# Attention's PSUM banks divided anew: three for scores, four for maxima, one head per exponential

### Which function is being tuned?

```python
term1 = jnp.einsum('bhqd,bhkd->bhqk', Q, K)
term2 = jnp.einsum('bhqd,kd->bhqk', Q, r)
term3 = jnp.einsum('hd,bhkd->bhk', u, K)[:, :, None, :]
term4 = jnp.einsum('hd,kd->hk', v, r)[None, :, None, :]
scores = (term1 + term3 + _rel_shift(term2 + term4)) / jnp.sqrt(dk)
attn = jax.nn.softmax(scores, axis=-1)
out = jnp.einsum('bhqk,bhkd->bqhd', attn, V).reshape(B, S, H * dv)
```

### Which lines change?

Score tiles are now of one head, in a ring of three banks; the maximum tiles have four banks; each exponential covers 512 columns and one head. The semaphore `exped` counts heads instead of pairs, GpSimd waits for both heads of a pair, and the list of weights has four entries of half the size for the scores of a step.

```diff
--- before.py
+++ after.py
@@ -361,8 +361,10 @@
         PARTS = 2
         KEPT = 2 * PARTS + 2 * QT
         DIAG = STEPS - QT
-        TILES = 2 * STEPS
-        NM = 3
+        TILES = QUAD * STEPS
+        NS = 3
+        NM = 4
+        assert TILES % NS == 0
         LEAD, TURN_LAG, OUT_AT = 25, 5, 4
         assert (NMAX + LEAD) % NM == (SLOTS - 1) % NM
         NP = 4
@@ -379,7 +381,7 @@
         nmaxT = sb("nmaxT", [QUAD * QT, 2, P], F16)
         summed = sb("summed", [P, CH], F32)
         rsum = sb("rsum", [P, QT, QUAD], F32)
-        sc_ps = ctx.enter_context(nc.psum_tensor("sc_ps", [P, 2, 2, CH], F32))
+        sc_ps = ctx.enter_context(nc.psum_tensor("sc_ps", [P, NS, CH], F32))
         mx_ps = ctx.enter_context(nc.psum_tensor("mx_ps", [P, NM, CH], F32))
         acc = ctx.enter_context(nc.psum_tensor("acc", [P, CH], F32))
 
@@ -545,29 +547,27 @@
                                                 start=(n == 0), stop=(n == 2), skip_group_check=True)
                 last.then_inc(slot_full, 1)
 
-            def score_tile(c, step, pair, buf):
+            def score_tile(c, step, h):
 
                 t = key_block(c, step)
-                for j in range(2):
-                    h = 2 * pair + j
-                    out = sc_ps[:, buf, j, :]
-                    q = lambda cls, a, b: qop[0:BIG_ROWS, c, cls, h, a:b]
-                    k = lambda kt: kexp[0:BIG_ROWS, h, kt * P:(kt + 1) * P]
-                    if step >= PARTS:
-                        split = min(max(t - c * QT, 0), QT) * P
-                        if t >= (c + 1) * QT:
-                            split = CH
-                        if split:
-                            last = nc.tensor.matmul(out[:, 0:split], k(t), q(HIGH, 0, split), start=True,
-                                                    stop=True, skip_group_check=True)
-                        if split < CH:
-                            last = nc.tensor.matmul(out[:, split:CH], k(t), q(LOW, split, CH), start=True,
-                                                    stop=True, skip_group_check=True)
-                    else:
-                        cls = HIGH if step == 0 else SUP
-                        for n in range(QT):
-                            last = nc.tensor.matmul(out[:, n * P:(n + 1) * P], k(c * QT + n), q(cls, n * P, (n + 1) * P),
-                                                    start=(n == 0), stop=(n == QT - 1), skip_group_check=True)
+                out = sc_ps[:, (QUAD * step + h) % NS, :]
+                q = lambda cls, a, b: qop[0:BIG_ROWS, c, cls, h, a:b]
+                k = lambda kt: kexp[0:BIG_ROWS, h, kt * P:(kt + 1) * P]
+                if step >= PARTS:
+                    split = min(max(t - c * QT, 0), QT) * P
+                    if t >= (c + 1) * QT:
+                        split = CH
+                    if split:
+                        last = nc.tensor.matmul(out[:, 0:split], k(t), q(HIGH, 0, split), start=True,
+                                                stop=True, skip_group_check=True)
+                    if split < CH:
+                        last = nc.tensor.matmul(out[:, split:CH], k(t), q(LOW, split, CH), start=True,
+                                                stop=True, skip_group_check=True)
+                else:
+                    cls = HIGH if step == 0 else SUP
+                    for n in range(QT):
+                        last = nc.tensor.matmul(out[:, n * P:(n + 1) * P], k(c * QT + n), q(cls, n * P, (n + 1) * P),
+                                                start=(n == 0), stop=(n == QT - 1), skip_group_check=True)
                 last.then_inc(scores, 1)
 
             def values(c, step):
@@ -581,8 +581,9 @@
             def take_bank(n, pos, last):
 
 
-                strict = pos == 0 and last != "before"
-                pe.wait_ge(slot_free, number(n, pos, last) + (NM if strict else 1))
+
+                over = 0 if last == "before" else NM - 1 if last and n == NIT * NCH - 1 else 2
+                pe.wait_ge(slot_free, number(n, pos, last) + 1 + (over if pos < 2 else 0))
                 return mx_ps[:, pos % NM, :]
 
             def needs_q(it, c):
@@ -616,9 +617,9 @@
                 pe.wait_ge(m_in[c], (it + 1) * 16 * 3)
                 if c == 0:
                     pe.wait_ge(kexp_in[0], (it + 1) * 16 * 4)
-                for pair in range(2):
-                    pe.wait_ge(exped, n * TILES + pair + 1)
-                    score_tile(c, 0, pair, pair)
+                for h in range(QUAD):
+                    pe.wait_ge(exped, n * TILES + h + 1)
+                    score_tile(c, 0, h)
 
 
             pe.wait_ge(kmax_set, 16 * 3)
@@ -630,7 +631,7 @@
 
             WEIGHTS = []
             for t in range(1, STEPS + 1):
-                WEIGHTS += 2 * [8 if t < STEPS else 4] + [10 if t <= PARTS else 16 if t < STEPS else 0]
+                WEIGHTS += QUAD * [4 if t < STEPS else 2] + [10 if t <= PARTS else 16 if t < STEPS else 0]
 
             def turn(it, last):
                 for c in range(NCH):
@@ -642,11 +643,11 @@
 
                     def pace(t, part):
 
-                        due = min(len(seq), SLOTS * sum(WEIGHTS[:3 * (t - 1) + part]) // sum(WEIGHTS))
+                        due = min(len(seq), SLOTS * sum(WEIGHTS[:5 * (t - 1) + part]) // sum(WEIGHTS))
                         if not more:
                             due = len(seq) if t >= 2 else 0
                         while done[0] < due:
-                            if seq[done[0]] == "output" and (t, part) < (1, 3):
+                            if seq[done[0]] == "output" and (t, part) < (1, 5):
                                 return
                             emit(it, c, n, done[0], seq[done[0]], last)
                             done[0] += 1
@@ -656,22 +657,22 @@
                             kt = key_block(c, t)
                             if c == 0 and t >= PARTS and kt % 4 == 0 and kt:
                                 pe.wait_ge(kexp_in[kt // 4], (it + 1) * 16 * 4)
-                            for pair in range(2):
-                                pe.wait_ge(exped, n * TILES + (2 * t + pair) - 2 + 1 + 2)
-                                score_tile(c, t, pair, pair)
-                                pace(t, pair + 1)
+                            for h in range(QUAD):
+                                pe.wait_ge(exped, n * TILES + (QUAD * t + h) - NS + 1 + NS)
+                                score_tile(c, t, h)
+                                pace(t, h + 1)
                         elif more:
                             first_scores(nit, nc_, n + 1)
-                            pace(t, 2)
+                            pace(t, 4)
                         if t == PARTS + 1:
                             pe.wait_ge(evacuated, n + 2)
                         if t > DIAG:
                             pe.wait_ge(joined, (n * QT + (t - DIAG)) * 2 + 2)
                         else:
-                            pe.wait_ge(exped, n * TILES + 2 * t + 2)
+                            pe.wait_ge(exped, n * TILES + QUAD * t + NS)
                         if t > PARTS:
                             values(c, t - 1)
-                        pace(t, 3)
+                        pace(t, 5)
 
             with pe.Fori(0, NIT - 1) as it:
                 turn(it, False)
@@ -685,7 +686,7 @@
 
         @block.scalar
         def _(act):
-            act.sem_inc(exped, 2)
+            act.sem_inc(exped, NS)
             load_kmax(act, 0, 0)
             load_sinusoids(act, d, kmax, kmax_set)
             act.wait_ge(q_in[0], 16 * q_total[0])
@@ -695,19 +696,20 @@
                 load_kexp(act, 0, s)
 
             def exp_step(c, n, t):
-                for pair in range(2):
-                    act.wait_ge(scores, n * TILES + 2 * t + pair + 1)
+                for h in range(QUAD):
+                    pair, j = divmod(h, 2)
+                    act.wait_ge(scores, n * TILES + QUAD * t + h + 1)
                     if t < PARTS:
-                        into = joint[:, (c + t) % 2, pair]
-                        if pair == 0 and t == 0:
+                        into = joint[:, (c + t) % 2, pair, j]
+                        if h == 0 and t == 0:
                             act.wait_ge(parted, n * 2 + 2)
-                        elif pair == 0:
+                        elif h == 0:
                             act.wait_ge(joined, n * QT * 2 + 2)
                     else:
-                        into = prob[:, (2 * t + pair) % NP]
-                        if pair == 0:
+                        into = prob[:, (2 * t + pair) % NP, j]
+                        if h == 0:
                             act.wait_ge(pv_done, n * KT + t - 1)
-                    nc.scalar.activation(into, sc_ps[:, pair, :, :], ACT.Exp, scale=SCALE).then_inc(exped, 1)
+                    nc.scalar.activation(into, sc_ps[:, (QUAD * t + h) % NS, :], ACT.Exp, scale=SCALE).then_inc(exped, 1)
 
             for t in range(PARTS):
```

(6 more changed lines are left out.)

### What does the profiler show before the change?

The page is one execution under the profiler, slowest core; times in us unless marked ns, Lnnn a source line. Parts: engine busy times, 40 slices in busy tenths (PEclk is TensorE's granted clock), DMA queues, the critical chain, the costliest instruction groups (busy, mean ns, idle before and its releaser), DMA issues. The chain is left out here.

```text
span 2734.9 us, 59197 instructions
## 1 busy us (share of the span) xinstructions
PE 2390.0 (87%) x18056; PEld 1256.4 (46%) x18056; DVE 2022.8 (74%) x4449; ACT 1472.1 (54%) x1981; POOL 1037.7 (38%) x1295
## 2 busy tenths in 40 slices
PE   5729999999999999999999999997801999999991
PEld 2313333333334334333333433332701888888881
DVE  4539998998998998998998999990640566565555
ACT  3412666666666666666666666666210444444443
POOL 5624243234234234224324323323247253222374
PEclk9855999999999999999999999999955999999995
DMA  8999212002012011011111101000143222221154
GB/s 214 220 163 332 84 28 58 16 28 58 16 28 58 16 28 52 22 27 47 27 27 41 33 25 39 23 1 23 49 156 139 79 84 84 78 80 40 34 91 136
DMA packets 184093, 190.29 MB, mean 70 GB/s; under 512 B 37528, under 2 KB 165528, under 8 KB 183704
## 3 DMA queue, kind: packets, MB, share of 16 engines
q1 hardware_dynamic: 151240, 116.37, 17.2%
q0 software_dynamic: 15696, 41.02, 4.7%
q10 hardware_dynamic: 16896, 29.63, 3.6%
HBM read 115.65 MB, written 70.90 MB: 68 GB/s over the span
## 5 line engine op out<-in xcount | busy, mean ns | idle before, releaser
L766 DVE TENSOR_REDUCE part<-mx_ps 128x1 f32<-128x512 f32 (+1 forms) x2048 | 1240.3, 651 | 125.7 <-PE mx_ps L539 99.9
L710 ACT ACTIVATE prob<-sc_ps 128x1024 f32<-128x1024 f32 x1024 | 992.0, 1021 | 464.5 <-PE sc_ps L564 275.8
L539 PE MATMUL mx_ps<-kmax,qop 96*128 96x512 f16 (+3 forms) x2400 | 709.6, 348 | 51.9 <-DMA qop<-scratch_qs 47.9
L576 PE MATMUL acc<-prob,vals 128*32 128x512 f32 x4096 | 545.5, 605 | 6.0 <-POOL prob L837 6.0
L809 POOL TENSOR_SCALAR_AFFINE_SELECT prob<-prob 128x256 f32<-128x256 f32 x256 | 104.6, 408 | 1006.6 <-ACT prob L710 1006.6
L539 PEld LDWEIGHTS mx_ps<-kmax,qop 96*128 96x128 f16 x2400 | 209.4, 97 | 595.1 <-DVE part L766 331.2
L1369 PE MATMUL gu<-xh,half 128*128 128x256 f16 (+1 forms) x3744 | 391.0, 259 | 5.8 <-DVE xh L1473 5.8
L564 PE MATMUL sc_ps<-qop,kexp 97*128 97x512 f16 (+3 forms) x1280 | 360.3, 347 | 4.0 <-ACT joint L710 0.8
L1369 PEld LDWEIGHTS gu<-xh,half 128*128 128x128 f16 x3744 | 329.2, 98 | 42.8 <-issue 8.7
L561 PE MATMUL sc_ps<-qop,kexp 97*128 97x512 f16 (+3 forms) x1152 | 328.0, 348 | 3.9 <-ACT prob L710 3.1
L1422 ACT ACTIVATE act_out<-gu,ball 128x256 f32<-128x256 f32 (+1 forms) x312 | 139.5, 447 | 299.8 <-PE gu L1369 298.6
(11 more groups left out here) (152 smaller groups left out, 2050.7 us busy)
## 6 DMA issues: line engine op xcount, KB each, us to landing
qop<-scratch_qs SPq DMA_DIRECT2D x480, 64.0 KB, 2.3
raw<-in_w ACTq DMA_DIRECT2D x16, 1024.0 KB, 10.6
scratch_xs<-zero POOLq DMA_DIRECT2D x23, 528.0 KB, 13.9
scratch_ys<-zero POOLq DMA_DIRECT2D x22, 512.0 KB, 34.4
xin<-scratch_xs SPq DMA_DIRECT2D x41, 256.0 KB, 2.7
scratch_qs<-stg SPq DMA_DIRECT2D x16, 512.0 KB, 6.8
scratch_vs<-vst SPq DMA_DIRECT2D x32, 256.0 KB, 7.5
raw<-in_wg ACTq DMA_DIRECT2D x8, 1024.0 KB, 5.1
```

The costliest lines, as they stand in the source:

```text
L539: last = nc.tensor.matmul(bank[:, col:col + width], q(cls), kmax[0:NSPLIT, h, run[0] * P:run[0] * P + width], start=True, stop=True, skip_ ...
L576: last = nc.tensor.matmul(acc[32 * h:32 * h + 32, :], vals[:, key_block(c, step), h, :], prob[:, (2 * step + h // 2) % NP, h % 2, :], star ...
L710: nc.scalar.activation(into, sc_ps[:, pair, :, :], ACT.Exp, scale=SCALE).then_inc(exped, 1)
L766: nc.vector.reduce_max(into, mx_ps[:, pos % NM, 0:width], AX).then_inc(slot_free, 1)
```

### What were the times without the change?

| | us |
|---|---|
| median of 3 runs | 2,737.75 |
| lowest, highest | 2,734.47, 2,745.13 |
| the profiled execution's own time | 2,736.75 |
| its span in the profile | 2,734.9 |
| busy: TensorE | 2,390.0 (87%) |
| busy: VectorE | 2,022.8 (74%) |
| busy: ScalarE | 1,472.1 (54%) |
| busy: GpSimd | 1,037.7 (38%) |

### What happened to the run time?

The kernel now needs 2.0% more time.

The changed kernel takes 2,794.78 us (median of 4 runs, 2,791.62 to 2,794.95) against 2,740.03 us before in the same comparison: a ratio of 1.0198, 95% interval 1.0175 to 1.022. It is 55 us slower.

What follows compares the result with a forecast made beforehand. It took TensorE and VectorE, both near full, to bound attention: a step of 3.05 to 3.07 us, TensorE's 2.84 us plus its wait, against 3.08 us gave about 10 us less: 2,728 us, range 2,670 to 2,790 us.

Steps and rivals of the forecast that it cites:

- TensorE and VectorE are both nearly full: Attention turns: in 400 us TensorE is busy 391.94 us and VectorE 363.48 us, against ScalarE's 266.92 us.
- a quiet step takes 2.96 us: Middle of an attention turn: 2.96 us from one masked maximum to the next, VectorE without a gap.
- tile 3 would start 1.23 us after tile 0: Score tiles of one step: 0.49 us to exponential 0, 0.64 us of exponential, 0.1 us of release.
- the stand would be 0.23 us a step: TensorE ahead of score tile 3: reaches it after 1.0 us of other work, then waits 0.23 us.
- a step becomes 3.05 to 3.07 us: Attention step: TensorE's own 2.84 us of work plus its wait ahead of tile 3.
- hardly under 3.08: about 10 us less in all: Whole kernel: new step of 3.05 to 3.07 us against an average 3.08 us, saving about 10 us.
- nothing else would change but a few tenths of a microsecond in the two steps without values: ScalarE may cost a few tenths of a microsecond in two steps without values; nothing outside attention moves.
- the fourth bank is worth at most 65 us: Maximum tiles: one more held during the values; VectorE's floor of 2.96 us a step allows 65 us at best.
- ScalarE's longer work would hardly count: Attention steps: ScalarE goes from 1.94 to about 2.4 us, under the pace except in two steps without values.
- The strongest way to the other side: Release or exponential 0.1 us longer, or one maximum tile between: 0.35 us stand, 2,795 us; slower by over 0.5%: 0.36.
- the 0.46 us predicted: ScalarE per attention step, exponentials halved to 512 columns: from 1.94 us to about 2.4 us.

### Why was the prediction wrong?

The main cause of the measured outcome is the ring of three score tiles. A step writes four tiles, so in a ring of three score tile 3 of a step may start only when exponential 0 of the same step has freed its bank. TensorE stands there in nearly every step: these waits come to 2.73 us in a turn of 18 steps, against 0.06 us before. Two kernels that differ in nothing but this ring (exponentials of one head and three banks for maxima in both) took 2,744.04 us with four score tiles and 2,815.34 us with three. The changed kernel with maximum tiles moved in front of tile 3, and nothing else altered, took 2,744.57 us instead of 2,794.78 us.

The loss has three parts, worked out from the starts of the score matmuls: 30 us in steps 4 to 17 of the 32 turns, 15 us in the first four steps of the turns without a loop return, and 16.5 us at the six returns of the loop; about 4 us were gained before the first turn's end. The third part goes with TensorE's clock: at the six returns about 495 matmuls kept the array busy 78.0 us at a mean granted clock of 0.75, against 63.5 us at 0.87 before. What keeps the clock low there is not shown.

The steps of the prediction, one by one:

- That TensorE and VectorE are both nearly full, and that a quiet step takes 2.96 us: right. Before, 2.95 us; with the stand filled by maximum tiles, 2.96 us.
- That tile 3 would start 1.23 us after tile 0: the mechanism was right and the size a little high. It is 1.14 to 1.16 us in all steps from 4 to 16: 0.49 us to the start of the exponential, as predicted, 0.60 us of exponential for 0.64, and 0.05 us of release for 0.1. On the first part, the Trainium skill, page "TensorE: Matmul & The Clock Gate", section "Single matmul latency", states (398 + N)/2.4 ns for a matmul at full clock, 379 ns at 512 columns; the trace agrees with 0.38 us. On the second, the Trainium skill's page "ScalarE: Activation LUTs", section "What ACT_TABLE_LOAD costs", states 186 ns and 0.833 ns an element for an ACTIVATE with immediate scale and bias, which by estimate is 0.61 us at 512 columns. The trace agrees: the 512-column exponential, whose row names no operand for a bias, measured 0.609 us on average. The 0.64 us came from a row that did not fit: its 447 ns are the mean of two shapes of another activation, with a second operand (`ball`), 474 ns at 256 columns and 368 ns at 128.
- That the stand would be 0.23 us a step: the waits ahead of tile 3 are 2.73 us a turn, 0.15 us a step. The maximum tiles between are uneven: in the quiet steps with two of them the stand is 0.06 us, in those with a single tile about 0.3 us (0.28 and 0.32 us), and among the first scores of a turn, where none lies between, 0.49 us.
- That a step becomes 3.05 to 3.07 us, from 2.84 us of TensorE's own work and the stand: nearly right for the quiet step, which is 3.02 us, but by two misses that cancel. The stand is 0.06 us and not 0.23, and the own work is 3.02 - 0.06 = 2.96 us and not 2.84: a quiet step holds five maximum tiles at 0.22 us each, where the sum took an average of 4.7 at 0.2 us. With five tiles TensorE had no slack in a quiet step, so even a stand of 0.06 us lengthens it.
- The step that failed is the next one, that this is "hardly under 3.08: about 10 us less in all". The 3.08 us were the length of a whole turn, 52.0 us, over 16.9 steps by weight, and so held the turn's first scores, its output and the return of the loop. The new length was modelled for an undisturbed step and held against that average. The like of it before was the undisturbed step: 41.65/14 = 2.98 us over steps 4 to 17, against 42.59/14 = 3.04 us after. That is 0.94 us a turn lost, 30 us in 32 turns, where the prediction had 10 us gained.
- That nothing else would change but a few tenths of a microsecond in the two steps without values: the first four steps of a turn became 0.59 us longer (9.20 to 9.79 us), mostly the stand of 0.49 us among the first scores. At the six returns of the loop they grew from 82.4 to 98.9 us in sum. Neither term was in the sum.
- Averaging over the steps also took for granted that a step with less to do stays shorter. Before, the step with one maximum tile fewer took 2.74 us; in the changed kernel it takes 3.02 us like the others, since the way from tile 0 over its exponential to tile 3, the values and the next tile 0 is the same. The tile saved only lengthens the stand, from 0.06 to 0.28 us.
- That the fourth bank is worth at most 65 us: no run exceeds it. It was worth 20 to 24 us beside the stand (2,815.34 to 2,794.78 us, from two comparisons) and 51 us once the stand was filled (2,795.48 to 2,744.57 us).
- That ScalarE's longer work would hardly count: right. With four score tiles in the ring and exponentials of 512 columns the ratio to before was 1.0024, at most 9 us by its interval.

The strongest way to the other side that the prediction named gave the measured time, 2,795 us, but by a stand of 0.35 us in every step, which only the steps with a single maximum tile between came near; over a turn the stand averaged 0.15 us. That this number was met is luck.

### What carries over to other kernels?

In a ring of buffers between two engines, count the distance in items: with three banks and four tiles to a step the fourth waits for the first of its own step, and that way (matmul, start of the consumer, its whole duration, release) took 1.14 to 1.16 us here in every step from 4 to 16. Either keep one more buffer, or put enough independent work between the two that they start that far apart anyway, with buffers to hold it: with only three banks for the maximum tiles the moved tiles made TensorE wait for VectorE instead, and the kernel took 2,795.48 us for 2,744.57 us. And when a new step length comes from a model of the undisturbed step, compare it with the undisturbed step of the profile, never with a turn divided by its steps; a wait inside each step also takes away the gain that light steps had given.

### What did the runs show of the hardware that was not expected?

Exponentials of 512 columns ran closer together than one alone suggests: each lasts 0.59 to 0.62 us, but four in a row end 2.06 us after the first start, 0.48 to 0.49 us from start to start. Two of 1,024 columns took 1.94 us. Halving them costs 0.12 us in four heads, not the 0.46 us predicted.

At the returns of the loop the clock can fall. In the changed kernel, the stretch after one of them:

```profile
676.00:680.00 4.00, 2.51 (x29) 1.26 (x27) 2.95 (x6) 2.07 (x4) 3.03 (x4) 1.00 0.03 6
680.00:684.00 4.00, 2.86 (x20) 2.25 (x21) 0.78 (x2) 2.02 (x4) 0.87 (x1) 0.56 0.46 134
684.00:688.00 4.00, 3.67 (x14) 1.98 (x13) 2.35 (x5) 1.71 (x5) 3.92 (x4) 0.50 0.55 134
688.00:692.40 4.40, 4.40 (x22) 1.50 (x20) 3.07 (x6) 2.79 (x6) 2.03 (x1) 0.69 0.37 97
```

and the same return in the kernel before:

```profile
666.00:670.00 4.00, 2.37 (x29) 1.29 (x27) 2.97 (x6) 1.94 (x2) 3.11 (x5) 1.00 0.07 21
670.00:674.00 4.00, 3.03 (x29) 2.08 (x30) 2.27 (x4) 1.94 (x2) 1.34 (x3) 1.00 0.52 145
674.00:679.20 5.20, 3.69 (x26) 1.32 (x25) 3.57 (x9) 3.77 (x4) 5.20 (x3) 1.00 0.56 138
```

TensorE was busy 2.51 and 2.86 us in two stretches of 4 us, and the granted clock fell to 0.50, that is 1.2 GHz, where it stayed while the engine was busy again; before, it was busy 2.37 and 3.03 us and kept 2.4 GHz. The kernel before lost its clock after other returns, the next one among them:

```profile
878.60:883.60 5.00, 5.00 (x28) 3.58 (x29) 2.54 (x4) 2.05 (x2) 2.66 (x3) 0.50 0.58 150
```

The first four steps of the six turns after a return, in sum (from the windows between the starts of their score tiles; all kernels do some 495 matmuls there):

```
                                        us   PE busy   mean clock
before                                82.4      63.5         0.87
ring of 4, 3 banks for maxima         83.0      65.7         0.86
ring of 3, 3 banks, tiles moved       86.6      66.4         0.88
ring of 3, 3 banks                    96.5      74.7         0.77
changed kernel (ring of 3, 4 banks)   98.9      78.0         0.75
ring of 3, 4 banks, tiles moved      101.3      82.6         0.68
```

The length of the returns goes with the clock: of the 16.5 us between the kernel before and the changed one, 14.5 us are the same matmuls keeping the array busy longer. The clock was low in at least some of these stretches in every kernel: in four of six before, in all six with the ring of four. What the three slowest have in common is a ring of three, but the kernel with three banks and moved tiles has it too and kept the clock of the kernel before. Why the clock stays low longer in those three is not shown.
